# Softmax denominators moved by VectorE, projection one unit behind, and split operands sent directly from two queues

## The diff under test

The denominators are shifted by VectorE's `stream_shuffle` from `nd` into `dn`, which ScalarE reads, and the shift matrix goes. `project(u - 1)` takes the place of `project(u - 2)`, with its output in bank 1 beside `po`. The MLP chain of a half begins at turn 0 with `centred` (banks 4 to 7), where it began at turn 1 with `centred_pairs` (banks 2 and 3). Images 1 and 3 get their operands by direct moves too, the left side from GpSimd's queue, the right from SyncE's; `split_rows` goes, and `token_rows` has another layout.

```diff
-        po, pdn = ps[:, 1, 0:256], ps[:, 1, 256:512]
-        ppr = ps[:, 0, 3 * P:4 * P].rearrange("p (w n) -> p w n", w=2)
+        po = ps[:, 1, 0:256]
+        ppr = ps[:, 1, 2 * P:3 * P].rearrange("p (w n) -> p w n", w=2)
...
-            def denominators(u):
-                pe.wait_ge(a_nd, u + 1)
-                nc.tensor.matmul(pdn, const("shift"), nd[:, u % 2].rearrange("p i n -> p (i n)"),
-                                 start=True, stop=True).then_inc(a_den, 1)
...
+            def denominators(u):
+                dve.wait_ge(a_nd, u + 1)
+                after(dve, a_ld, u)
+                nc.vector.stream_shuffle(dn[:], nd[:, u % 2].rearrange("p i n -> p (i n)"), SUMS_ROWS).then_inc(a_den, 1)
...
             def project(u):
                 pe.wait_ge(a_ots, u + 1)
-                after(pe, a_k32, done["keys"])
-                after(pe, a_vx, done["values"])
+                pe.wait_ge(a_nd, done["summed"])
...
                 if k == 1:
-                    exp_scores(u, first=second_norm, third=lambda: variances_pairs(pe, 2 + 2 * blk, pair))
                     pe.wait_ge(s_ln[pair], 2 * blk + 3)
+                    exp_scores(u)
...
+                    if u > 0:
+                        project(u - 1)
                     max_scores(u + 1, 2)
                     max_scores(u + 1, 3)
+                    if k == 0:
+                        pe.wait_ge(a_exp, 4 * u + 4)
+                        pe.wait_ge(a_res, u)
+                        centred(pe, 2 + 2 * blk, pair, (xa, xb)[blk])
                     sums(u)
+                    if k == 0:
+                        variances(pe, 2 + 2 * blk, pair)
+                    elif k == 1:
+                        pe.wait_ge(a_red, 4 * u + 8)
+                        expand(pe, blk, pair)
...
+                if u > 0:
+                    denominators(u - 1)
+                if k == 3:
                     first_keys(u + 1)
+                    residual(dve, u - 1)
+                else:
+                    spread(u + 1)
...
-            def operands(i):
-                h, j = divmod(i, 2)
-                sp.wait_ge(n_kept[h], 16 * SLOTS)
-                for dst, first in ((lop, 1), (rop, 0)):
-                    sp.dma_start(dst[0:3 * C, i].bitcast(F32), split_rows[h, first:first + 3, j]).then_inc(n_ops[i], 16)
...
-                sp.dma_start(by_image(token_rows[h]), half_cols(xb, h)).then_inc(n_tokens[h], 16)
+                sp.dma_start(token_rows[h].rearrange("s j c t -> (s j c) t"), half_cols(xb, h)).then_inc(n_tokens[h], 16)
...
             direct_rows(sp, 0, RIGHT_SIDE, n_ops[0])
-            keep_high(0)
-            keep_low(0)
-            operands(1)
+            direct_rows(sp, 1, RIGHT_SIDE, n_ops[1])
             keep_tokens(0)
             shift_row(0)
...
             direct_rows(sp, 2, RIGHT_SIDE, n_ops[2])
             shift_row(2)
-            keep_high(1)
-            keep_low(1)
+            direct_rows(sp, 3, RIGHT_SIDE, n_ops[3])
+            shift_row(3)
             keep_tokens(1)
-            shift_row(3)
-            operands(3)
...
             att_pool(pool, between)
+            direct_rows(pool, 1, LEFT, n_left[1])
             split(pool, 1)
-            direct_rows(pool, 2, LEFT, n_left)
+            for i in (2, 3):
+                direct_rows(pool, i, LEFT, n_left[i])
             nl_pool(pool)
...
                 exp_scores(u, middle=lambda: ahead(0, 1), third=lambda: ahead(2, 3))
-                denominators(u - 1)
+                project(u - 1)
                 ahead(4)
                 sums(u)
-                project(u - 2)
-                ahead(5, 6)
-                project(u - 1)
-                denominators(u)
-                ahead(7)
+                ahead(5, 6, 7, 8)
                 nl_rows(0)
-                ahead(8, 9)
-                pe.wait_ge(n_cr, 1)
                 project(u)
+                ahead(9)
```

More of the change, by code:

```diff
@@ L63, in shape_constants @@
     cols["ident"] = np.eye(P, dtype=f)
-    cols["shift"] = (p[:, None] == (p - x + 16 + x % 16)[None]).astype(f)
     tok = np.arange(WTOK)
@@ L241, in build @@
         nd = sb("nd", [P, 2, 4, WTOK])
+        dn = sb("dn", [P, 4 * WTOK])
         lden = sb("lden", [P, 4 * WTOK])
@@ L272, in build @@
         n_c = [sem(f"n_c{u}") for u in range(HALVES * IMGS)]
-        n_left = sem("n_left")
-        n_kept, n_tokens = [[sem(f"{n}{h}") for h in range(HALVES)] for n in ("n_kept", "n_tokens")]
+        n_left = [sem(f"n_left{i}") for i in range(QUAD)]
+        n_tokens = [sem(f"n_tokens{h}") for h in range(HALVES)]
         n_xq = [sem(f"n_xq{u}") for u in range(HALVES * IMGS)]
@@ L592, in att_tensor @@
         def att_tensor(pe, ahead, last):
-            done = {"values": 0, "keys": 0, "projected": 0}
+            done = {"values": 0, "keys": 0, "projected": 0, "summed": 0}
             def bank_0_read():
@@ L599, in bank_0_read @@
                 after(pe, a_vx, done["values"])
-                after(pe, a_res, done["projected"])
             def values(u):
@@ L674, in sums @@
                 after(pe, a_nd, u)
-                after(pe, a_ld, u)
+                after(pe, a_res, done["projected"])
                 for i in range(IMGS):
@@ L682, in sums @@
                 mm.then_inc(a_pv, 1)
-            def denominators(u):
-                pe.wait_ge(a_nd, u + 1)
-                nc.tensor.matmul(pdn, const("shift"), nd[:, u % 2].rearrange("p i n -> p (i n)"),
-                                 start=True, stop=True).then_inc(a_den, 1)
+                done["summed"] += 1
             def project(u):
                 pe.wait_ge(a_ots, u + 1)
-                after(pe, a_k32, done["keys"])
-                after(pe, a_vx, done["values"])
+                pe.wait_ge(a_nd, done["summed"])
                 after(pe, a_res, u)
@@ L715, in att_tensor @@
                 more = blk == 0
[L716 to L721, removed]
                 def next_unit():
@@ L727, in att_tensor @@
                 if k == 1:
-                    exp_scores(u, first=second_norm, third=lambda: variances_pairs(pe, 2 + 2 * blk, pair))
                     pe.wait_ge(s_ln[pair], 2 * blk + 3)
+                    exp_scores(u)
                 elif k == 2:
                     exp_scores(u, third=lambda: contract(pe, blk, pair))
-                elif early:
+                elif k == 3:
                     pe.wait_ge(s_ln[pair], 4)
@@ L736, in att_tensor @@
                     exp_scores(u)
-                if k == 2:
-                    denominators(u - 1)
[L740 to L744, removed]
-                    project(u - 2)
[L746 to L752, removed]
+                if k == 3:
+                    project(u - 1)
+                    max_scores(u + 1, 0)
+                    max_scores(u + 1, 1)
                     max_scores(u + 1, 2)
-                    pe.wait_ge(a_qx, u + 2)
-                    project(u - 2)
                     sums(u)
@@ L758, in att_tensor @@
                     max_scores(u + 1, 3)
-                elif k != 2:
+                elif k == 2:
+                    values(u + 1)
+                    pe.wait_ge(s_mres[pair], blk + 1)
+                    max_scores(u + 1, 0)
+                    max_scores(u + 1, 1)
+                    project(u - 1)
+                    if more:
+                        pe.wait_ge(a_exp, 4 * u + 4)
+                        centred(pe, 3, pair, xb)
+                    max_scores(u + 1, 2)
+                    max_scores(u + 1, 3)
+                    if more:
+                        variances(pe, 3, pair)
+                    sums(u)
+                else:
+                    max_scores(u + 1, 0)
+                    max_scores(u + 1, 1)
                     values(u + 1)
@@ L764, in att_tensor @@
                         pe.wait_ge(s_late, 16)
+                    if u == 0:
+                        pe.wait_ge(s_fold, FOLDED)
                     if u > 0:
[L766 to L770, removed]
+                        project(u - 1)
                     max_scores(u + 1, 2)
                     max_scores(u + 1, 3)
-                    if u == 0:
-                        pe.wait_ge(s_fold, FOLDED)
+                    if k == 0:
+                        pe.wait_ge(a_exp, 4 * u + 4)
+                        pe.wait_ge(a_res, u)
+                        centred(pe, 2 + 2 * blk, pair, (xa, xb)[blk])
                     sums(u)
-                if k == 0:
-                    project(u - 1)
[L778 to L786, removed]
+                    if k == 0:
[3 more added lines that the diff above has]
+                        expand(pe, blk, pair)
+            last(exp_scores, sums, project)
         def att_scalar(act, ahead):
@@ L839, in sums_logs @@
                 after(act, a_rden, u)
-                nc.scalar.activation(lden[:], pdn, ACT.Ln).then_inc(a_ld, 1)
+                nc.scalar.activation(lden[:], dn[:], ACT.Ln).then_inc(a_ld, 1)
             def invert_sums(u):
```

(120 more changed lines are left out.)

## The program it belongs to

```python
t = layernorm(x as tokens, pe_g, pe_b)                    # 32 images, 1024 tokens, 32 channels
for i, shift in enumerate((0, 4)):                        # two Swin blocks, windows of 8x8, 8 heads of 4
    h = roll(layernorm(t, n1g, n1b), -shift); xw = windows(h)
    q, k, v = split(xw @ qw + qb); a = softmax(q * SCALE @ k.T + bias (+ mask))
    t = t + roll(unwindow((a @ v) @ pw + pb), shift)
    t = t + gelu(layernorm(t, n2g, n2b) @ f1w + f1b) @ f2w + f2b
# non-local block on the image, n = 1024 tokens
f = softmax(xf.T @ xf);  y = f @ (xf.T @ Wg.T + bg);  out = Wz @ y + bz + x
```

## Where the time went without the edit

| | us |
|---|---|
| median of 3 runs (lowest, highest) | 306.0 (305.44, 307.0) |
| the profiled execution: its own time, its span | 308.0, 306.2 |
| spans of the 8 cores | 299.5 to 306.2 |

### Profiler output for the unedited kernel

One profiled execution on the slowest core, in us unless ns is written; L12 is line 12 of the kernel. 1 busy time (PEld: TensorE's weight loads), 2 busy tenths in 40 slices (PEclk: granted clock), 3 DMA queues, 4 the chain that ended last, 5 costly groups with the idle time before them and its releaser, 6 DMA issues.

```text
span 306.2 us, 8100 instructions; the slowest of 8 cores (299.5 to 306.2 us)
## 1 busy us (share of the span) xinstructions
PE 220.4 (72%) x3234; PEld 120.7 (39%) x3234; DVE 159.4 (52%) x300; ACT 170.5 (56%) x417; POOL 113.0 (37%) x157
## 2 busy tenths in 40 slices
PE   2988797899978998879998674004998007479982
PEld 1554464554445553455444440003363004236430
DVE  2178977767466745666586473002568003428412
ACT  1467778669856778666796427002476004328880
POOL 4325757664944729745557300000141001011111
PEclk9959999999997999989999998555899756959997
DMA  6533000000230200001103111111041112200000
GB/s 162 150 81 116 4 2 3 2 2 3 69 73 11 60 5 3 2 2 35 39 3 84 59 51 52 43 70 46 14 115 54 51 56 74 67 16 11 10 19 17
DMA packets 8257, 13.30 MB, mean 43 GB/s; under 512 B 1084, under 2 KB 3292, under 8 KB 8220
## 3 DMA queue, kind: packets, MB, share of 16 engines
q1 hardware_dynamic: 7356, 11.21, 13.0%
q0 software_dynamic: 384, 0.79, 0.9%
q10 hardware_dynamic: 480, 0.79, 0.9%
HBM read 4.90 MB, written 3.15 MB: 26 GB/s over the span
## 4 chain that ended last, share of the span: by engine, by line
PE 34%; DMA 19%; SPq 12%; DVE 6%; ACT 5%; issue 4%; POOL 2%; DVEq 0%; POOLq 0%; ACTq 0%
DMA rop<-cr 7%; DMA split_rows<-lo 6%; DMA token_rows<-xb 6%; PE ps L1278 6%; PE ps L1332 3%; SPq L1529 3%; PE ps L636 3%; SPq L1554 3%; PE ps L441 3%; SPq L1518 3%; PE ps L680 2%; PE ps L666 2%; DVE mneg L951 2%; PE ps L648 2%; PE ps L659 2%
## 5 line engine op out<-in xcount | busy, mean ns | idle before, releaser
L1278 PE MATMUL ps<-rop,lop 127*128 127x512 f32 (+1 forms) x128 | 45.4, 471 | 50.1 <-DMA rop<-cr 26.1
L1396 DVE TENSOR_REDUCE m<-ps 128x1 f32<-128x512 f32 x64 | 41.5, 680 | 69.7 <-PE ps L1278 69.7
L1026 POOL TENSOR_TENSOR kbx<-k,cst 64x1024 fp32r<-64x1024 f32 (+1 forms) x32 | 57.1, 1787 | 39.1 <-ACT k L800 21.2
L1478 ACT ACTIVATE ex<-ps 128x512 f32<-128x512 f32 x64 | 35.5, 603 | 55.9 <-PE ps L1278 55.9
L951 DVE TENSOR_REDUCE mneg<-ps 128x8 f32<-128x512 f32 x64 | 41.9, 686 | 27.8 <-PE ps L636 27.6
L1278 PEld LDWEIGHTS ps<-rop,lop 127*128 127x128 f32 (+1 forms) x128 | 24.6, 212 | 66.2 <-DMA rop<-cr 27.3
L815 ACT ACTIVATE ex<-ps 128x512 f32<-128x512 f32 x64 | 33.6, 600 | 14.1 <-PE ps L666 14.1
L636 PE MATMUL ps<-kbx,qm 128*128 128x512 f32 x64 | 26.8, 470 | 7.1 <-DVE mneg L951 2.7
L1492 POOL TENSOR_TENSOR tmp<-nd,rcp 128x128 f32<-128x128 f32 x7 | 3.2, 458 | 67.0 <-DVE rcp L1412 67.0
L943 DVE SCALAR_TENSOR_TENSOR qx<-ps,folds,cst 128x512 f32<-128x512 f32 x32 | 22.4, 741 | 0.1
L666 PE MATMUL ps<-bst,keyhot 128*128 128x512 f32 x64 | 20.8, 429 | 0.0
(11 more groups left out here) (138 smaller groups left out, 340.7 us busy)
## 6 DMA issues: line engine op xcount, KB each, us to landing
split_rows<-hi SPq DMA_DIRECT2D x6, 256.0 KB
kbx<-byr SPq DMA_DIRECT2D x4, 256.0 KB, 3.6
kbx<-bmq SPq DMA_DIRECT2D x4, 256.0 KB, 3.6
kbx<-bmq SPq DMA_DIRECT2D x8, 128.0 KB, 3.0
lop<-split_rows SPq DMA_DIRECT2D x2, 384.0 KB
rop<-split_rows SPq DMA_DIRECT2D x2, 384.0 KB
xa<-x_dram ACTq DMA_DIRECT2D x4, 128.0 KB, 6.3
byk<-biases_dram SPq DMA_DIRECT2D x4, 128.0 KB, 6.3
```

The costliest lines, as they stand in the source:

```text
L1026: nc.gpsimd.tensor_tensor(pairs(kbx, b, a)[r, ws], k32[r, b, ws].unsqueeze(2).broadcast_to([64, count, NH, WTOK]), head8[r].unsqueeze(1).u ...
L1278: return nc.tensor.matmul(out, lhs[:, i, nb * P:(nb + 1) * P], rhs[:, i, h * HALF:(h + 1) * HALF], start=True, stop=True)
L1396: nc.vector.tensor_reduce(m16[:, i % 2, nb, half:half + 1], max_bank(m), AX_X, ALU.max).then_inc(n_red, 1)
L1478: nc.scalar.activation(e3[:, e % BLOCKS, :], exp_bank(e), ACT.Exp).then_inc(n_exp, 1)
```

## A guess before measuring

TensorE was taken to bound the attention units, SyncE's queue the hand-over. From 306 us, 40 us of waits and 4 us in the units came off, giving 262 us; the forecast was 260 us, range 252 to 272.

## Timing with the edit

Change in run time: -16.3%.

The kernel took 256.14 us (255.05 to 258.07) against 306.31 us before; the ratio is 0.837, with a 95% interval of 0.8315 to 0.8426. The profiled execution took 256.18 us, its slowest core 254.3 us.

The account below looks back on a forecast made before the run.

Parts of the forecast that it names:

- the limit in the attention units: Attention units, 40 to 160 us: TensorE bounds the kernel there, busy about 88% of the time.
- waiting on SyncE's queue in the hand-over to the non-local block: Hand-over, 160 to 275 us: TensorE waits 26.1 us for the shift row and 20.4 us under "issue".
- the operands leave DRAM: Hand-over: split rows skip DRAM; every image goes by 64 KB moves, which land in 2.1 us for image 0.
- the layout only for the tokens: Token stores: 128 outer rows replace two, which were taken to occupy about two of 16 DMA engines.
- 38 to 41 of 46.5 us: Hand-over: the part of TensorE's 46.5 us of waits expected to go.
- the last MLP loses its cover: Hand-over: the last MLP and half 1's split lose the pause that hid part of them; no separate size.
- The first fear: Hand-over: GpSimd issues image 1's left rows only after its last normalise, keeping some wait; no separate size.
- The units: Attention: shift matmul leaves TensorE (0.43 us, 16 times, 6.9 us); 4 us gained, as MLP chains wait before `sums` and share banks.
- The way to the other side: Whole kernel: direct moves cost no less and the shuffle delays `spread`; about 311 us; chance of slower 0.02.
- The 311 us: Whole kernel: the time named if the strongest case for a slower kernel came true.
- The first part: Hand-over: 12 issues per half on GpSimd and the shared queue delay operands by the 46 us they save.
- the remaining waits: Hand-over: what stays of TensorE's 46.5 us of waits once the expected 38 to 41 us go.

## Looking back

### Why the prediction held, and which of its sizes were off

The main cause of the 50 us is the shape of the stores to DRAM. In the kernel before, each 256 KB store of a half was written with two outer rows and kept some 2.2 of 16 DMA engines busy (a share of 0.14, 53 GB/s). Five such stores a half stood in SyncE's queue with the reads of the next image's operands, the shift rows (the negated maxima that the second scores need) stood behind them, and TensorE waited. With the stores' layout changed to 128 outer rows, still through DRAM and in the same order, and the reads only cut in two, the kernel took 267.33 us, ratio 0.8661 (0.8606 to 0.8716): 41.0 of the 50 us. While the spread stores ran, together with the direct moves of image 0, the share was 0.92 in place of 0.14. This fits the rule of the Trainium skill's page "DMA: Bandwidth & Descriptors", section "Rules for kernel authors", that an outermost dimension of fewer than 16 rows confines the whole DMA to at most that many engines. The trace agrees to within a few tenths of an engine, with all of the core's transfers counted: in the kernel before it was 2.2 engines while two-row stores ran, and 3.2 (a share of 0.20, 80 GB/s) from 199 to 203 us, while the reads of three rows ran with the token store behind them.

**What bounds the kernel.** The prediction had TensorE as the limit in the attention units and waiting on SyncE's queue in the hand-over to the non-local block. The second held: with the moves of the change alone the kernel took 259.93 us (ratio 0.8439, 0.8373 to 0.8505), with the units alone 306.26 us (0.995, 0.9919 to 0.9981). The first held only in part: the units' new order took 6.9 us of matmuls off TensorE, by the prediction's count, and gave 1.5 to 2.1 us (see the units below).

**Why the shift rows come early.** It named first that the operands leave DRAM, and the layout only for the tokens. As parts of this change they have that order: with the two token stores alone put back to two rows the kernel took 261.66 us (0.8501), 4.0 us more. But what made the operands' trip dear was the layout of its stores and not the trip. Step by step from the kernel before, the layout of all ten stores gave 41.0 us. Reads of 32 rows in place of 3 gave 1.5 us more (0.0049 of the ratio, inside the intervals), at 264.45 us (0.8612). Going direct from there gave 5.3 us (0.0173); this step includes that one shift row is issued ahead of the second token store. The units gave the last 2.1 us (0.0069, inside the intervals). In the trace of the trip with reads of 32 rows SyncE spends 210.7 to 221.3 us issuing, 12 of the reads among it, ahead of a shift row; so part of the 5.3 us is issue time.

**How much of the wait goes.** It expected 38 to 41 of 46.5 us to go, since GpSimd issues image 1's left rows late and the last MLP loses its cover. On the slowest core the idle time ahead of the non-local block's score matmuls fell from 50.1 to 4.7 us, by 45.4 us. This is the term that was sized too low, by some 5 us. The first fear did not come true: the one DMA wait left among them is 2.2 us, for the low part of image 0's right side. The last MLP did come into the open, as the prediction said: from 177.80 to 195.33 us its steps stand in the chain that ended last. But TensorE had score matmuls to run beside it and was busy 11.15 of the 12 us from 180 to 192, so little waiting came of it.

**The clock, which it left out.** In the holes of the kernel before the granted clock fell: with TensorE busy 0.77 of the 16 us from 195 to 211 us it was 0.50, the level of 1.2 GHz; from 211.2 to 222 us, with TensorE busy again, the mean was 0.73, and from 222 to 235 us 1.00, the level of 2.4 GHz. After a hole eight matmuls of the sums took 1.87 us, and the next eight, 4 us later, 0.99 us (start us, us, what, in the chain of the kernel before):

```profile
272.60 1.87 PE ps L1332 x8
...
276.83 0.99 PE ps L1332 x8
```

In the kernel after, the clock was 1.00 from 192 to 233 us, though 0.52 from 180 to 192 us on that core. The 128 score matmuls and the 128 matmuls of the sums took 63.9 us before and 60.3 us after on the slowest core, 3.6 us that no wait shows. The waits and these matmuls make 49.0 us, and the start of the first split of the tokens (into high and low parts, on GpSimd), 2.7 us earlier on the slowest core (162.9 to 160.2), brings it to 51.7 of the 51.9 us of the span.

**The units.** It counted 4 us from a shift matmul that leaves TensorE (0.43 us, 16 times, 6.9 us). The run of the units alone gave 0.5%, 1.5 us; added to the moves they gave 2.1 us; the first split began 2.0 us earlier in the median of the cores. So this term was set about 2 us too high. VectorE's shuffle takes as long as the matmul did, 439 ns, and from 160 us on it stands in the chain once. Core 6, 30 to 175 us (busy us, mean ns, then idle time ahead):

```profile
L941 DVE STREAM_SHUFFLE dn<-nd 128x256 f32<-128x256 f32 x16 | 7.0, 439 | 0.0
```

Part of the 6.9 us went into new waits of TensorE. On core 6, 40 to 154 us, the listed waits came to 11.0 us before and 13.5 us after (total us, times, longest us), before and after:

```profile
PE ps L636 <- ACT qm L809: 1.9, 2, 1.0
PE ps L607 <- POOL hs L1014: 1.8, 1, 1.8
...
PE ps L648 <- ACT lnv L388: 1.1, 2, 0.6
```
```profile
PE ps L616 <- ACT vx L814: 2.7, 2, 1.4
PE ps L647 <- ACT lnv L388: 2.6, 3, 0.9
```

The last row is the MLP chain (the feed-forward layers' work inside the units) that now begins a unit earlier: the next unit's scores wait until ScalarE has read the variances out of the shared banks, 2.6 us where it was 1.1.

**The way to the other side.** It feared that the issues on GpSimd and the shared queue would cost what they save and that the shuffle would hold up VectorE's `spread`. The 311 us that it named for this is not the sum of its terms: 16 times 0.5 us on 306 us is 314 us, or 310 us with the 4 us of the units. The first part did not happen: with all four images moved directly the 64 KB moves land in 2.2 to 2.4 us. The second shows in small: in the kernel after, on core 6, ScalarE's copies of the values wait 4.6 us for `spread` (three times; 1.2 us, once, before), and TensorE waits 2.7 us for those copies. `spread` was also moved to a later place in every fourth unit, so the shuffle's own share in this is not shown. The units are faster all the same.

The sum came to 262 us, 260 was named, with no term for the difference, and 256.1 measured: the terms were right in kind, the remaining waits were put too high by about 5 us, the clock's 3.6 us was missing, and the units' 4 us should have been about 2. That the last error offsets part of the other two is luck.

### What to carry to other kernels

Before a DRAM round trip is taken out, look at the DMA share while it runs: 0.14 at 53 GB/s says that most engines have nothing to do, and a layout whose outer dimension spreads the transfer may be most of the cure, as it was here (41.0 of 50 us). A 2 KB transfer pays for what stands ahead of it in its queue (a shift row landed 17.04 us after its issue), so read its landing time as that of the queue. When a wait goes, look also at the granted clock of the work behind it: the same 256 matmuls took 3.6 us less on one core and 5.5 us less on another.

### What was not expected of the hardware

An issue on SyncE takes long itself when its queue is full of narrow stores. In the kernel before, the issues of the low part's stores took 4.79 us each, and the longest issue of a shift row 8.39 us; with the same stores spread over 128 rows the issues of the low part's stores took at most 0.59 us, and after the change the longest issue of a shift row 0.72 us (duration ns, minimum/median/maximum), before and after:

```profile
L1533 SPq DMA_DIRECT2D split_rows<-lo x2: 4786/4790/4794, 173.1 to 230.8; - x2
L1547 SPq DMA_DIRECT2D rop<-cr x8: 602/666/8391, 194.1 to 289.2; - x8
```
```profile
L1514 SPq DMA_DIRECT2D rop<-cr x8: 602/626/717, 177.1 to 237.2; - x8
```

After the change the cores differ by 9 us (245.2 to 254.3), and all of that lies ahead of the second split: the rest takes 57.1 us on every core. Most of it goes with the granted clock in the units. From 120 to 155 us cores 0, 2 and 6 had 1.00 and came to the first split at 154.4 to 155.2 us; the other five had 0.90 to 0.94 and came there at 159.7 to 161.4 us. Up to 4 us more lie between the two splits (33.0 to 37.0 us). Core 6 and core 4 (the column after the five engines is the clock):

```profile
120.00:155.00 35.00, 28.26 (x498) 15.85 (x494) 22.94 (x47) 27.20 (x74) 20.70 (x23) 1.00 0.08 17
```
```profile
120.00:155.00 35.00, 26.11 (x452) 14.43 (x436) 22.79 (x45) 22.97 (x65) 19.90 (x22) 0.94 0.07 17
```

Core 6 came to its first split at 158.8 us before and at 154.4 us after, with the clock at 1.00 from 120 to 155 us both times: 4.4 us, more than the 2.0 us of the median over the cores. Why some cores lost the clock there was not tried, nor whether the low clock is the cause of their delay or goes along with longer waits.
